# Edge list of a graph layer: 100 unpaced GpSimd column writes and 67 TensorE permutations in place of 47 paced writes and 120 permutations

### What does this kernel compute?

```python
h = sigmoid(layernorm(x) @ wenc.T + benc)              # 1250 x 500, the encoder
h2 = h @ conv_weight                                   # the projection
agg = segment_sum(h2[src] * edge_weight[:, None], dst, num_segments=1250)
x = x + (agg + h @ lin_weight.T) @ wdec.T + bdec
# then: a 4-expert top-2 layer, a relational graph layer (8 relations, the same edges), an 8-expert layer
```

### What does the change do?

The constant `SCATTERED` goes from 47 to 100, and with it `PERMUTED = ET - SCATTERED` from 120 to 67; GpSimd's wait on `perm_done` ahead of each write is dropped. SyncE's wait for the writes follows the constant.

```diff
-SCATTERED = 47
+SCATTERED = 100
@@
             pool.wait_ge(list_zero, 16)
             pool.wait_ge(scatter_ready, 1)
-            for n, t in enumerate(range(ET - SCATTERED, ET)):
-                if n:
-                    pool.wait_ge(perm_done, n * (PERMUTED - 8) // SCATTERED)
+            for t in range(ET - SCATTERED, ET):
                 pool.indirect_dma_start(list_dram, bass.IndirectOffsetOnAxis(ap=e_at[:, t:t + 1], axis=0),
                                         e_rec[:, t, :], None).then_inc(scattered, 16)
```

### What does the profiler show before the change?

One profiled execution on the slowest core, in us unless ns is written; L12 is line 12 of the kernel. 1 busy time (PEld: TensorE's weight loads), 2 busy tenths in 40 slices (PEclk: granted clock), 3 DMA queues, 4 the chain that ended last, 5 costly groups with the idle time before them and its releaser, 6 DMA issues.

```text
span 2634.9 us, 29284 instructions
## 1 busy us (share of the span) xinstructions
PE 2444.4 (93%) x9679; PEld 1711.2 (65%) x9679; DVE 1639.7 (62%) x2605; ACT 867.9 (33%) x1550; POOL 807.4 (31%) x784
## 2 busy tenths in 40 slices
PE   5998999969999979999999999999999997967998
PEld 3563333644444448788888888887777776836786
DVE  8787777541133367645546545558988887856564
ACT  2001223321111133322211221238888883133332
POOL 1234777001111115655610000025545450003443
PEclk9999999979999989999999999999999998988999
DMA  4005777355333247553453354268778884447874
GB/s 151 1 21 175 207 206 199 92 203 186 107 118 111 80 162 256 180 175 137 136 203 135 124 187 146 106 235 267 240 250 271 271 271 162 141 174 270 314 279 153
DMA packets 194697, 467.86 MB, mean 178 GB/s; under 512 B 27816, under 2 KB 28616, under 8 KB 194584
## 3 DMA queue, kind: packets, MB, share of 16 engines
q1 hardware_dynamic: 104312, 225.37, 24.7%
q0 software_dynamic: 63008, 191.19, 23.2%
q10 hardware_dynamic: 27264, 49.88, 5.0%
HBM read 372.06 MB, written 100.43 MB: 179 GB/s over the span
## 4 chain that ended last, share of the span: by engine, by line
PE 78%; DMA 8%; DVE 7%; issue 4%; ACT 2%; POOL 1%; DVEq 0%; SPq 0%; ACTq 0%; POOLq 0%
PE pair L1281 8%; PE pair L1283 8%; PE pair L1282 8%; PE pair L1161 6%; PE pair L1181 6%; PE pair L1068 4%; PE pair L1007 3%; PE pair L1047 3%; DMA rows_y<-y_rows,l_row 3%; PE pair L1299 2%; PE pair L1302 2%; PE pair L1029 2%; PE pair L1316 2%; PE pair L1317 2%; PE pair L1318 2%
## 5 line engine op out<-in xcount | busy, mean ns | idle before, releaser
L924 POOL DMA_INDIRECT rows_y<-y_rows,l_row x184 | 210.3, 1143 | 213.8 <-PE pair L1302 192.0
L1281 PE MATMUL pair<-sq_h,xh 128*128 128x512 f32 x700 | 272.5, 389 | 2.7 <-DVE sq_l L2203 2.7
L1283 PE MATMUL pair<-sq_l,xh 128*128 128x512 f32 x700 | 272.3, 389 | 0.0
L1282 PE MATMUL pair<-sq_h,xl 128*128 128x512 f32 x700 | 272.3, 389 | 0.0
L1442 ACT ACTIVATE sq_h<-quad 128x512 fp32r<-128x512 f32 x196 | 123.0, 634 | 451.9 <-PE pair L1283 447.2
L2291 DVE SCALAR_TENSOR_TENSOR low_y<-rows_y,l_inv,high_y 128x1024 fp32r<-128x1024 f32 x184 | 233.6, 1281 | 58.4 <-ACT high_y L1442 57.6
L1442 ACT ACTIVATE high_y<-rows_y,l_inv 128x1024 fp32r<-128x1024 f32 x184 | 210.9, 1146 | 70.5 <-DMA rows_y<-y_rows,l_row 64.7
L901 POOL DMA_INDIRECT inv_ring<-inv_count,at_ring x184 | 185.9, 1010 | 70.8 <-issue 52.5
L864 POOL DMA_INDIRECT XT<-h_rows,l_src x184 | 178.4, 969 | 74.5 <-issue 38.1
L2203 DVE TENSOR_TENSOR sq_l<-quad,sq_h 128x512 fp32r<-128x512 f32 x196 | 131.6, 696 | 97.5 <-ACT sq_h L1442 96.7
L1068 PE MATMUL pair<-XT,XN 128*128 128x504 f32 x368 | 189.1, 637 | 0.0
(11 more groups left out here) (370 smaller groups left out, 5088.4 us busy)
## 6 DMA issues: line engine op xcount, KB each, us to landing
quad<-in_L_gnn_weight SPq DMA_DIRECT2D x28, 1024.0 KB, 5.6
xh<-sum_parts SPq DMA_DIRECT2D x14, 1280.0 KB
xl<-sum_parts SPq DMA_DIRECT2D x14, 1280.0 KB
y_rows<-u ACTq DMA_DIRECT2D x70, 256.0 KB, 2.2
tok_raw<-in_L_ffn_w SPq DMA_DIRECT2D x8, 2048.0 KB, 13.4
tok_raw<-in_L_ffn_w SPq DMA_DIRECT2D x16, 1024.0 KB, 12.4
exp_bg<-bias_gelu_rows SPq DMA_DIRECT2D x23, 512.0 KB, 5.0
x_rows<-X SPq DMA_DIRECT2D x20, 512.0 KB, 6.6
```

Source lines behind the costliest of these rows:

```text
L924: pool.indirect_dma_start(rows_y[s % RING1][:], None, y_rows, bass.IndirectOffsetOnAxis(ap=l_row8[:, s:s + 1], axis=0)).then_inc(y_in[s % ...
L1281: mm(o, high[:, k, :], sq_h[:, k, :], start=(k == 0), stop=False)
L1282: mm(o, low[:, k, :], sq_h[:, k, :], start=False, stop=False)
L1283: last = mm(o, high[:, k, :], sq_l[:, k, :], start=False, stop=(k == KE - 1))
```

### How fast was the old version?

| | before |
|---|---|
| median of 3 runs | 2636.09 us (2630.46 to 2643.25) |
| profiled execution, its own time | 2637.17 us |
| its span | 2634.9 us |
| PE busy | 2444.4 us (93%) |
| DVE busy | 1639.7 us (62%) |
| ACT busy | 867.9 us (33%) |
| POOL busy | 807.4 us (31%) |
| mean granted TensorE clock | 0.971 |

### What happened to the run time?

New time over old: 0.9885, so faster.

The changed kernel takes 2610.9 us (median of 4 runs, 2606.64 to 2615.55), beside 2636.16 us (2630.46 to 2643.25) for the kernel before: ratio 0.9885, 95% interval 0.9859 to 0.9911. The difference of the medians is 25.3 us, their quotient 0.9904; the interval of the ratio is worth 23 to 37 us. The profiled execution of each kernel (2606.64 and 2637.17 us) differs by 30.5 us, and their spans by 30.2 us.

A forecast was written before the change was run, and what follows sets the result against it. TensorE was taken as the bound between 59 and 222 us; removing 33 us there, with both branches at about 192 us and 1 to 3 us for the decoder load, starts gathers 32 us earlier: 2604 us, range 2592 to 2622.

The forecast's parts named there:

- TensorE bounds the stage, and 53 permutations less are worth 33 us: Between 59 and 222 us: TensorE is the bound without a gap; 53 columns removed at 0.62 us save 33 us.
- GpSimd writes 100 columns unpaced at 1.25 us each, and the list is ready at 192 us: GpSimd's list writes: 100 from 58.7 us end at about 184 us; landing, list load and VectorE's preparation lead to 192 us.
- Two branches meet almost evenly: Before the first h2 gather: h2 lies in memory at about 192 us, the list is ready at 192 us.
- The decoder load meets the last stores and costs 1 to 3 us: Right behind the list load, the 2 MB decoder load meets the last h2 stores, costing 1 to 3 us.
- The first gather starts near 194 us: First gather of h2 rows: starts near 194 us, 32 us earlier than at 225.99 us.
- the 189 us of the sum: TensorE's projection: should end near 222.2 - 33 = 189 us, before an eviction of 0.60 us and a 2.1 us store.
- What follows is a dependent sequence that shifts with the gathers: Everything after the first h2 gather: a dependent sequence that shifts with it, 32 us earlier.
- The predicted 32 us: Start of the first h2 gather: 32 us earlier, with what follows shifting along.
- the predicted 2604 us: Whole kernel's time: 2604 us, range 2592 to 2622; faster by over 0.5% given 0.85.
- The way to the other side, writes queuing up at 2.3 us each or GpSimd slowed by VectorE: GpSimd's 100 writes end at 289 us, gathers start near 297 us, kernel about 2707 us; slower by over 0.5% given 0.07.

### Why was the prediction right in direction and near in size?

The main cause: 53 column permutations, two TensorE passes and 0.62 us each, left TensorE's chain between 59 and 222 us, in which the kernel before never had TensorE idle (50.00 us busy of 50, from 100 to 150 us and from 150 to 200 us), so VectorE, which builds the matrices for it, didn't hold it up. GpSimd's gathers of the projected rows h2 wait for the index lists and for all h2 stores, and both waited for that chain: the lists for its last permutation, the stores for its last projection matmul. The gathers started at 197.7 us in place of 226.0 us. With 53 permutations left out and no write added they started at 194.3 us; with 53 writes added and no permutation removed they stayed at 226.4 us and the kernel's time at 0.9992 of that before.

What ends last in front of the gathers changed with it. In the kernel before it was the list: its last permutation came behind the last projection matmul, VectorE's index lists were ready at 225.7 us, and the stores had landed by 224.3 us. In the changed kernel the lists were ready at 192.1 us and the last store had landed at 196.9 us.

- **TensorE bounds the stage, and 53 permutations less are worth 33 us.** Right, a little too high. The projection's last eviction started at 190.09 us, in place of 221.63 us: 31.5 us earlier. Only 52 of the 53 lay ahead of that eviction (32.1 us), and 0.6 us came back as idle time between encoder and projection, where the kernel before had a permutation to do. With 28 permutations less than before (75 writes) the gathers came 17.2 us earlier, 0.61 us for each. The idle time, in the chain of waits of the changed kernel:

```profile
154.87 0.61 issue
155.48 27.99 PE pair L1045 x65
```

- **GpSimd writes 100 columns unpaced at 1.25 us each, and the list is ready at 192 us.** Right: 1.265 us each, ready at 192.1 us. The Trainium skill, "DMA: Bandwidth & Descriptors", section "Anatomy of one DMA — SWDGE (gpsimd) path", gives a DMA about 2 us of mostly completion latency; the trace agrees, 2.1 us from issue to landing for these 8-byte rows. That latency is paid once, behind the last write; the train's rate is GpSimd's 0.96 us of work and 0.30 us of issue.
- **Two branches meet almost evenly.** Right. The list was ready at 192.1 us; the last store, issued at 190.7 us, would have landed at 192.8 us with the 2.05 us that it took when the decoder load was moved behind it. With 134 writes GpSimd's branch won: the gathers started at 237.8 us, with TensorE long idle. With 75 writes TensorE's did.
- **The decoder load meets the last stores and costs 1 to 3 us.** The right mechanism, mis-sized: this is the step that missed. The load was issued at 186.46 us and took 10.2 us; the last h2 store, issued at 190.71 us, had landed by 196.9 us, after 6.2 us in place of 2. With the load moved behind the stores the store took 2.05 us and the gathers started at 194.3 us: 3.4 us earlier by the clock of the span, in a run whose list writes and stores lay up to 0.8 us later. So the collision cost about 4 us at the first gather. The trace of the kernel before already held the price: there the 256 KB store that was issued 1.7 us behind the 2 MB load took 7.1 us, against a median of 2.0 us. In both kernels the store that was caught landed within 0.5 us of the load: at 217.6 us beside 217.9 us in the kernel before, at 196.9 us beside 196.7 us in the changed one. The same page of the Trainium skill, section "Queues, rings and completion order", says that each DMA engine takes turns between the queues that have work, a packet at a time; the run with the load moved bears out that the two queues share the engines, the size comes from the trace alone.
- **The first gather starts near 194 us.** It started at 197.7 us, 3.7 us later. Beside the 2 us by which the collision was taken too small, the projection ended 1.1 us later than the 189 us of the sum, and the sum had no term for the hand-over from the last landing to the first gather, 0.8 us here (196.92 to 197.72 us); it had rounded 191.7 us up to 192 us.
- **What follows is a dependent sequence that shifts with the gathers.** Mostly right. The lead was 28.3 us at the first gather, 29.0 us at the last, 30.9 us when the relational layer's matmuls began, 27.7 us at that layer's last gather, 28.0 us at the last layer's first gather and 30.2 us at the end. In the kernels whose gathers started at 194.3 us the lead at the relational layer's last gather was no larger, 27.2 us with the decoder load moved and 26.2 us with the 53 permutations left out: that the 3.4 us reach the end is not shown. The predicted 32 us was thus 1.8 us above this pair of profiled executions, and 6.7 us above the medians' difference of 25.3 us, whose interval, 23 to 37 us, holds it. That the pair comes so near has some luck in it: 2.2 of its 30.2 us are a last layer that happened to be shorter, 254.7 us in place of 256.9 us. The median of 2610.9 us lies 6.9 us above the predicted 2604 us. The late first gather is worth 3.7 us of it at most, and the rest is within the scatter between executions, 8.9 us over the four of the changed kernel: see the last section.
- **The way to the other side, writes queuing up at 2.3 us each or GpSimd slowed by VectorE**, did not come: 100 writes at 1.265 us, while VectorE built one-hot matrices for the first two thirds of them, and 134 at 1.285 us.
- **Leaving out the pacing** had no share in it. With the pacing put back the last write started within 0.5 us of the same time (184.2 us, 183.8 us without) and the kernel took 2609.4 us (0.9888 of before). An encoder step with its permutation takes TensorE 1.48 us, so 59 permutations let 100 writes through at 0.87 us each on average, faster than GpSimd issues them.

### What carries over to other kernels?

When work is moved from the engine on the path to an idle one, price both branches to the instruction where they meet: the one loses its duration per item (0.62 us of TensorE here), the other gains its time per item (1.265 us of GpSimd), and past the crossing each further item costs. Then look which transfers start on the same event that is being moved: here a 2 MB load that nothing needed for 200 us had lain on a 256 KB store that nothing waited for yet, and came to lie on the last one, which held the first gather up by about 4 us, beside the 28.3 us that it gained. The slowest transfer of a group in the trace of the kernel before (7.1 us beside a median of 2.0 us) tells such a price ahead; its median hides it. A wait can be dropped or kept freely once the rates on its two sides show that it doesn't bind.

### What did the runs show of the hardware that was not expected?

The last layer takes two different lengths. From its first token gather to the end: 254.7 us (the changed kernel), 254.8 (75 writes and 92 permutations), 256.9 (the kernel before), 257.3 (the changed kernel with the pacing put back), 259.4 (the kernel before with 53 writes more); and 267.7 (the changed kernel with the decoder load behind the stores), 267.8 (134 writes and 33 permutations), 270.9 (the kernel before with 53 permutations left out). ScalarE's wait for the experts' weights goes with it. The same group, ScalarE splitting the first weights, in the changed kernel and then in the one with the decoder load behind the stores (count, busy us, mean ns, idle time before and what ended it):

```profile
L1440 ACT ACTIVATE tok_w1h<-tok_raw 128x512 fp32r<-128x512 f32 x64 | 34.2, 622 | 16.1 <-DMA tok_raw<-in_L_ffn_w 12.4 <-PE pair L1362 3.7
```
```profile
L1439 ACT ACTIVATE tok_w1h<-tok_raw 128x512 fp32r<-128x512 f32 x64 | 34.2, 620 | 28.3 <-DMA tok_raw<-in_L_ffn_w 24.6 <-PE pair L1361 3.7
```

That wait is 12.4 to 14.0 us in the five short ones and 24.6 to 28.4 us in the three long ones. The 1 MB loads of these weights land after 12.8 us (median) in the first of the two kernels and after 14.7 us in the second. The kernel with the decoder load moved computes the same values as the changed one and its other three runs took 2604.9 to 2609.4 us, where the profiled one took 2619.4 us: so it is likely that the length changes between executions of one kernel, though only the profiled one shows its stages. With the 53 permutations left out all eight runs took 2620.0 to 2628.6 us; that kernel routes its tokens by other values, which may lengthen the layer every time. That this is also why the kernel before spreads from 2629.91 to 2652.69 us over 17 runs is likely but not shown, and what decides which length an execution takes stays open. For a change of 30 us it means that one pair of executions may be off by 13 us, and that the borders between stages tell more than the end.
